# Scans of a fused image kernel: differences on four quarters of TensorE, paired transposes, scores in a bank of their own, group work placed earlier

## What was changed

- `differences`: the second half of the heads takes its operands from the opposite partitions, so that the four products of a unit go (row half, column half) (0,0), (1,1), (1,0), (0,1) instead of (0,0), (1,1), (0,0), (1,1); one wait and one increment a unit in place of two. For that the pieces are also copied to the opposite partitions (`crossed`, 2 more DMAs a group), the spread takes 4 DMAs instead of 2, and rows and masks are laid out anew.
- `turn` and `take_turned`: two transposes (one chunk of both orders) every other unit in one bank, and three ScalarE copies for both, instead of one transpose and three copies in each unit.
- The scores get a PSUM bank for themselves.
- The group's sums, first cut and `beyond` are done up to two units before the former place, partly in the group before; cut, spread and crossing follow one unit or so earlier than before.
- `xdt` has 4 buffers instead of 2, and GpSimd forms it two units ahead instead of one.

```diff
-        xdt, toff = (S.sb2(n, [128, DI]) for n in ("xdt", "toff"))
+        xdt, toff = S.sb2("xdt", [128, DI], NX), S.sb2("toff", [128, DI])
+        crossed = S.sb2("crossed", [128, GROUP, SIDE], dtype=BF16)
-        AHEAD = 4
-        bct = S.sb2("bct", [128, 2, 128], AHEAD)
+        AHEAD = 2
+        bct = S.sb2("bct", [128, 2, PAIRS, 128], AHEAD)
-        misc_ps = [S.ps(f"misc{P}", [128, 512]) for P in range(PAIRS)]
+        turn_ps, score_ps = S.ps("turn", [128, 512]), S.ps("score", [128, 512])
...
             for n in range(UNITS):
                 P, c = unit(n)
                 keep(n)
+                if n + X_AHEAD < UNITS:
+                    step_in(n + X_AHEAD)
                 if n + 1 < UNITS:
-                    step_in(n + 1)
                     to_end(n + 1)
...
+            def turn(c):
+
+                after(pe, bct_ready, c)
+                for P in range(PAIRS):
+                    wait_loaded(pe, c * PAIRS + P)
+                    ins = pe.transpose(turn_ps[:, P * 128:(P + 1) * 128], buffer(bz, c * PAIRS + P).rearrange("p t n -> p (t n)"), ident[:])
+                ins.then_inc(turned, 1)
...
-                pe.wait_ge(spread_in[g % 2], (g // 2 + 1) * 2 * 16)
-                for half in range(2):
-                    after(pe, e_ready, 2 * n + half - 1)
-                    hs = slice(half * HALF_HEADS, (half + 1) * HALF_HEADS)
-                    for d in range(2):
-                        not_seen = unseen[part(d)].unsqueeze(1).to_broadcast([HALF, HALF_HEADS, SIDE])
-                        pe.matmul(diff_ps[d * HALF:d * HALF + SIDE, half, 0:HALF_E], own[part(d)], not_seen, start=True, stop=False)
-                    for d in range(2):
-                        rows = slice(d * HALF, d * HALF + ROWS)
-                        ins = pe.matmul(diff_ps[d * HALF:d * HALF + SIDE, half, 0:HALF_E], cut[g % 2][rows, x], spread[g % 2][rows, hs, x], start=False, stop=True)
-                    ins.then_inc(differed, 1)
+                pe.wait_ge(spread_in[g % 2], (g // 2 + 1) * SPREADS * 16)
+                after(pe, e_ready, 2 * n)
+                for half, d in ACROSS:
+                    at = d ^ half
+                    not_seen = unseen[part(at), half].unsqueeze(1).to_broadcast([HALF, HALF_HEADS, SIDE])
+                    pe.matmul(diff_ps[d * HALF:d * HALF + SIDE, half, 0:HALF_E], own[part(at)], not_seen, start=True, stop=False)
+                for half, d in ACROSS:
+                    at = (d ^ half) * HALF
+                    rows, hs = slice(at, at + ROWS), slice(half * HALF_HEADS, (half + 1) * HALF_HEADS)
+                    ins = pe.matmul(diff_ps[d * HALF:d * HALF + SIDE, half, 0:HALF_E], (cut, crossed)[half][g % 2][rows, x], spread[g % 2][rows, hs, x], start=False, stop=True)
+                ins.then_inc(differed, 1)
...
             sums_along(0)
             turn(0)
-            turn(1)
             sums(0)
+            sums_along(1)
...
-                if n // GROUP + 1 < NG:
-                    if n % GROUP == 0:
-                        sums_along(n // GROUP + 1)
-                    if n % GROUP == 2:
-                        sums(n // GROUP + 1)
-                if n + 2 < UNITS:
-                    turn(n + 2)
+                if n % GROUP == ALONG_AT and n // GROUP + 2 < NG:
+                    sums_along(n // GROUP + 2)
+                if n % GROUP == 2 and n // GROUP + 1 < NG:
+                    sums(n // GROUP + 1)
+                if n % PAIRS == 0 and n + PAIRS < UNITS:
+                    turn(n // PAIRS + 1)
                 within(n)
...
                 if g + 1 < NG:
                     if n % GROUP == 0:
-                        cut_first(g + 1)
-                    if n % GROUP == 1:
                         cut_second(g + 1)
                     if n % GROUP == 2:
+                        spread_pieces(g + 1)
                         decays(g + 1)
                     if n % GROUP == 3:
-                        spread_pieces(g + 1)
-                if g + 2 < NG and n % GROUP == 5:
+                        cross_pieces(g + 1)
+                if n % GROUP == ALONG_AT and g + 2 < NG:
+                    cut_first(g + 2)
+                if n % PAIRS == 0 and n + PAIRS < UNITS:
+                    take_turned(n // PAIRS + 1)
+                if g + 2 < NG and n % GROUP == 4:
                     copy_rates(g + 2)
...
-                if n // GROUP + 1 < NG:
-                    if n % GROUP == 0:
-                        beyond(n // GROUP + 1)
-                    if n % GROUP == 2:
-                        cut_pieces(n // GROUP + 1)
+                if n % GROUP == ALONG_AT + 1 and n // GROUP + 2 < NG:
+                    beyond(n // GROUP + 2)
+                if n % GROUP == 1 and n // GROUP + 1 < NG:
+                    cut_pieces(n // GROUP + 1)
```

More of the change, by code:

```diff
@@ L1202, in __init__ @@
     def __init__(self, S):
-        self.all = S.sb("scan_masks", [128, SUMS * 128 + 2 * SIDE + 2 * HEADS + 2])
+        self.all = S.sb("scan_masks", [128, SUMS * 128 + 3 * SIDE + 2 * HEADS + 2])
         self.loaded = S.sem("scan_masks_in")
         at = SUMS * 128
-        self.own, self.unseen = (self.all[:, at + k * SIDE:at + (k + 1) * SIDE] for k in range(2))
-        at += 2 * SIDE
+        self.own, self.unseen = self.all[:, at:at + SIDE], self.all[:, at + SIDE:at + 3 * SIDE]
+        at += 3 * SIDE
         self.pattern, self.one_row = (self.all[:, at + k * HEADS:at + (k + 1) * HEADS] for k in range(2))
@@ L1263, in scans @@
         bz = [S.sb2(f"bz{P}", [128, 2, 2, NS], NBUF) for P in range(PAIRS)]
+        NX, X_AHEAD = 4, 2
         HP2 = HP // 2
@@ L1272, in scans @@
         ROWS = CUT_ROWS + PIECES
+        HALF_CUT = CUT_ROWS // 2
+        SPREADS = 6
         spread = S.sb2("spread", [128, HEADS, GROUP, SIDE], dtype=BF16)
@@ L1275, in scans @@
         first_piece, second_piece, beyond_first = S.sb("first_piece", [128, GQ], BF16), S.sb("second_piece", [128, GQ], BF16), S.sb("beyond_first", [128, GQ])
-        own, unseen = (S.sb(n, [128, SIDE], BF16) for n in ("own", "unseen"))
+        own, unseen = S.sb("own", [128, SIDE], BF16), S.sb("unseen", [128, 2, SIDE], BF16)
+        crossed = S.sb2("crossed", [128, GROUP, SIDE], dtype=BF16)
         NE, E_AHEAD = 3, 2
@@ L1297, in scans @@
         yd_ps = S.ps("yd", [128, 512])
-        G = 128
         warm, blank = S.sem("warm"), S.sem("blank")
@@ L1309, in scans @@
         ds_in, d_sum, skipped, first_blank, rates_blank, visited = (S.sem(n) for n in ("ds_in", "d_sum", "skipped", "first_blank", "rates_blank", "visited"))
[L1310 to L1313, removed]
+        turned, bct_ready = S.sem("turned"), S.sem("bct_ready")
+        (xdt_ready, xdd_ready, m_ready, off_ready, toff_ready, kept_ready,
+         st_ready, s_ready, yd_ready, y_ready, g_ready) = (
+            S.sem2(n) for n in ("xdt_ready", "xdd_ready", "m_ready", "off_ready", "toff_ready", "kept_ready",
+                                "st_ready", "s_ready", "yd_ready", "y_ready", "g_ready"))
         ahead.stage(S)
         AHEAD_AT = 6
+        ALONG_AT = GROUP - 2
         BLANKS = PAIRS + 3
@@ L1427, in load_rates @@
                 after(sp, summed, g - 1)
-                after(sp, copied, g - 1)
+                after(sp, copied, 2 * (g - 1))
                 c = g * CHUNKS
@@ L1502, in step_in @@
                 wait_loaded(pool, n)
-                done(pool, yd_ready, n - PAIRS)
+                done(pool, yd_ready, n - NX)
                 at = DI + P * HEADS
                 steps = buffer(u, n)[:, at:at + HEADS].unsqueeze(2).to_broadcast([128, HEADS, HP])
-                pool.tensor_tensor(heads(xdt[P][:]), heads(buffer(u, n)[:, 0:DI]), steps, ALU.mult).then_inc(xdt_ready[P], 1)
+                pool.tensor_tensor(heads(xdt[n % NX][:]), heads(buffer(u, n)[:, 0:DI]), steps, ALU.mult).then_inc(xdt_ready[P], 1)
             def to_end(n):
@@ L1514, in to_end @@
                 to_the_end = decay(n, LATER).unsqueeze(1).unsqueeze(3).to_broadcast([128, 2, HEADS, HP2])
-                pool.tensor_tensor(xdd[P][:].rearrange("p t (h c) -> p t h c", h=HEADS), halves(xdt[P]), to_the_end, ALU.mult).then_inc(xdd_ready[P], 1)
+                pool.tensor_tensor(xdd[P][:].rearrange("p t (h c) -> p t h c", h=HEADS), halves(xdt[n % NX]), to_the_end, ALU.mult).then_inc(xdd_ready[P], 1)
             def keep(n):
@@ L1540, in add_first @@
                 pool.tensor_tensor(toff[P][:], toff[P][:], first[P][batch % 2][:, c % 2], ALU.add).then_inc(added[P], 1)
-            step_in(0)
+            for n in range(X_AHEAD):
+                step_in(n)
             to_end(0)
@@ L1563, in _ @@
             QUARTERS = ((0, 0), (1, 1), (0, 1), (1, 0))
[L1565 to L1570, removed]
+            ACROSS = ((0, 0), (0, 1), (1, 0), (1, 1))
+            def turn(c):
[4 more added lines that the diff above has]
+                ins.then_inc(turned, 1)
             def sums(g):
@@ L1578, in sums_along @@
             def sums_along(g):
```

(80 more changed lines are left out.)

## The program it belongs to

```python
dA = dt * A;  Acum = cumsum(dA, axis=-1)            # in a chunk
Lmat = where(tri, exp(Acum[:, None] - Acum[None, :]), 0)
xdt = x * dt
Y_diag = einsum('bcqhn,bcshn,bchqs,bcshp->bcqhp', C, B, Lmat, xdt)
states = einsum('bcqhn,bchq,bcqhp->bchpn', B, exp(Acum[-1] - Acum), xdt)
S_next = exp(Acum[-1]) * S + states
Y_off = einsum('bcqhn,bchpn,bchq->bcqhp', C, S, exp(Acum))
y = Y_diag + Y_off + x * D
```

## Baseline

| | |
|---|---|
| median of 3 runs | 1075.36 us (1072.95 to 1078.49) |
| profiled execution | 1069.15 us, span of its slowest core 1067.3 us |
| spans of the cores | 1057.0 to 1067.3 us |
| mean granted clock of the dies | 0.928 and 0.927 |
| busy share of the span | PE 84%, PEld 71%, DVE 60%, ACT 48%, POOL 47% |
| scans stage | from about 620 us to about 990 us of the span |

### Its profile

The page is one execution under the profiler, slowest core; times in us unless marked ns, Lnnn a source line. Parts: engine busy times, 40 slices in busy tenths (PEclk is TensorE's granted clock), DMA queues, the critical chain, the costliest instruction groups (busy, mean ns, idle before and its releaser), DMA issues. The chain is left out here.

```text
span 1067.3 us, 31531 instructions; the slowest of 8 cores (1057.0 to 1067.3 us)
## 1 busy us (share of the span) xinstructions
PE 897.4 (84%) x12794; PEld 761.9 (71%) x12794; DVE 640.7 (60%) x1073; ACT 515.7 (48%) x1072; POOL 504.1 (47%) x543
## 2 busy tenths in 40 slices
PE   2199999497997896899985189999999999999297
PEld 1177777497997794588775178888888888887176
DVE  1622222001213672688898468888888888898495
ACT  2134444253343331577986345555555555554375
POOL 2310000000000503566451379999999989899350
PEclk9999999698897896999998589999999999999599
DMA  9356687768841200134365745456665766662782
GB/s 181 80 176 180 196 188 191 226 161 212 220 135 24 87 1 9 69 95 148 121 186 145 189 108 139 130 159 181 190 183 154 188 185 182 175 186 81 203 217 60
DMA packets 150678, 158.59 MB, mean 149 GB/s; under 512 B 72037, under 2 KB 144437, under 8 KB 148598
## 3 DMA queue, kind: packets, MB, share of 16 engines
q1 hardware_dynamic: 144998, 140.96, 49.2%
q10 hardware_dynamic: 5536, 15.61, 5.4%
HBM read 96.91 MB, written 65.25 MB: 152 GB/s over the span
## 5 line engine op out<-in xcount | busy, mean ns | idle before, releaser
L1726 ACT ACTIVATE sc_e<-sc_ps_diff 128x336 f32<-128x336 f32 x224 | 89.2, 448 | 163.3 <-PE sc_ps_diff L1605 163.0
L1643 PE MATMUL sc_ps_yd<-sc_xdt,sc_m 64*56 64x32 f32 x5376 | 161.7, 214 | 3.9 <-issue 2.3
L1643 PEld LDWEIGHTS sc_ps_yd<-sc_xdt,sc_m 64*56 64x56 f32 x5376 | 148.6, 128 | 18.6 <-issue 5.1
L105 POOL TENSOR_TENSOR mo_gl<-space,mo_gh 96x1344 fp32r<-96x1344 f32 x1 | 4.4, 4417 | 231.6 <-ACT mo_gh L698 231.6
L1515 POOL TENSOR_TENSOR sc_xdd<-sc_xdt,sc_ecum 128x384 f32<-128x384 f32 x112 | 100.3, 896 | 22.9 <-ACT sc_ecum L1718 8.2
L655 DVE TENSOR_TENSOR space<-tp_ps_tp,space 96x448 f32<-96x448 f32 x42 | 23.5, 613 | 138.6 <-PE tp_ps_tp L610 137.8
L1506 POOL TENSOR_TENSOR sc_xdt<-sc_u 128x384 f32<-128x384 f32 x112 | 94.4, 843 | 23.6 <-PE sc_ps_yd L1643 21.7
L645 ACT COPY tp_o<-tp_ps_op 56x896 f32<-56x896 f32 x36 | 59.4, 1650 | 89.8 <-PE tp_ps_op L600 89.8
L1795 DVE TENSOR_TENSOR sc_m<-sc_e,sc_ps_misc 128x672 f32<-128x672 f32 x112 | 94.3, 842 | 9.9 <-PE sc_ps_misc L1612 9.9
L1524 POOL TENSOR_TENSOR sc_kept<-sc_state,sc_ecum 128x384 f32<-128x384 f32 x112 | 93.8, 838 | 0.0
L916 POOL TENSOR_TENSOR si_u<-si_u,si_part 128x448 f32<-128x448 f32 x56 | 66.4, 1186 | 47.3 <-ACT si_part L1001 41.9
(11 more groups left out here) (224 smaller groups left out, 2336.8 us busy)
## 6 DMA issues: line engine op xcount, KB each, us to landing
sc_u<-u SPq DMA_DIRECT2D x112, 178.5 KB
y<-sc_y SPq DMA_DIRECT2D x56, 168.0 KB
first<-sc_y SPq DMA_DIRECT2D x52, 168.0 KB
sc_first<-first SPq DMA_DIRECT2D x52, 168.0 KB
so_y<-y SPq DMA_DIRECT2D x22, 336.0 KB, 9.3
toeplitz<-tables SPq DMA_DIRECT2D x56, 126.0 KB
gated_w<-pr_xo SPq DMA_DIRECT2D x56, 126.0 KB
gated_h<-pr_xo SPq DMA_DIRECT2D x56, 126.0 KB
```

The source lines that it names most:

```text
L1643: ins = pe.matmul(yd_ps[half * HALF:half * HALF + SIDE, cols], m_[P][rows, h], xdt[P][rows, cols], start=True, stop=True)
L1726: act.activation(e[n % NE][:, hs].rearrange("p h q -> p (h q)"), diff_ps[:, half, 0:HALF_E], ACT.Exp).then_inc(e_ready, 1)
```

## Expected

TensorE bounds the scans, then GpSimd sets the pace: 0.19 us less a unit over 112 units gives 21 us, minus 3 us for a longer start, so 18 us less, 1057 us; 8 times in 10 between 1045 and 1069.

## Measured

Run time went up by 1.7%.

The changed kernel is slower: 1093.0 us (median of 5), against 1073.0 us of the kernel before beside it; ratio 1.017, 95% interval 1.014 to 1.021. The ratio leaves out one execution of the changed kernel in which one die was longer than the other at a lower granted clock. The slowest core of the profiled execution, core 0, took 1091.2 us, 24 us more than the slowest before; the eight cores, 1057 to 1067 us before, now lie between 1070 and 1091 us.

The account below looks back on a forecast made before the run.

Parts of the forecast that it names:

- PE is the bound: In the scans before the change, TensorE bounds: busy 78.58 of 80 us, against GpSimd 71.73 and VectorE 69.26.
- differences fall from 0.58 to about 0.29 us a unit: Difference products on PE: bf16 products on four quarters overlap as the state products do, 0.29 us less a unit.
- The rival that four bf16 streams would not overlap: Differences: four bf16 streams into two row halves don't overlap, PE stays at 3.2 us a unit, 1078 us; no separate chance.
- PE's work of 2.87 us a unit: TensorE in the scans: its work falls from 3.23 to about 2.87 us a unit through differences and paired transposes.
- Pairing the transposes saves 0.07 us a unit: Transposes on PE: pairing saves the drain ahead of every second one, some 0.07 us a unit.
- GpSimd then sets the pace at 3.10 us a unit, 21 us less in all: Scans: GpSimd's 2.95 us stay and engines wait on each other, 3.10 us a unit, 0.19 less over 112 units.
- GpSimd's wait before `xdt` goes with four buffers: GpSimd in the scans: its wait for the `within` products before `xdt`, 14.0 us in 87 units, goes.
- Six DMAs for two cost only at the start, 3 us: Start of the stage: earlier second-group sums, rates and cuts, plus six small DMAs for two, lengthen it by 3 us.
- The clock was taken as given: TensorE's granted clock in the scans: the forecast had no term for it; it read 1.00 before.

## Looking back

### Why the prediction was wrong

**The cause.** The change lost because TensorE, though it had less work, was made to stand, and most pauses of 1.5 us and more (47 of 62) were followed by several microseconds at half clock. In the mean of the cores the scans grew by 12 us, from 364.3 to 376.3. Among the cores of the changed kernel their length is 358 us plus 0.5 times the time at 1.2 GHz (a line through eight cores, correlation 0.87): the 35.9 us at 1.2 GHz cost 18 us. PE stood 32.2 us a core for 5.1 before, 27 us more. The work taken off TensorE then gave back some 33 us, 0.3 us a unit; that is an estimate, what is left of the sum. The metric takes the slowest core, which had 58 us at 1.2 GHz (29 us lost) and scans of 389 us, for 365 on the slowest core before. The Trainium skill, in "TensorE: Matmul & The Clock Gate", section "HAM oscillation — how this bites in real kernels", tells of a kernel whose waits for data throw the clock to half again and again, and counts half of the low time as lost. The trace agrees, with 0.5.

**Where the pauses come from, first.** Four DMA issues of 0.76 us each were put on ScalarE ahead of the exponential of the decay sums and of the copies of two transposes. That held ScalarE for 2.5 us in each group, and PE for 1.5 us before the scores, 22 us of waits a core for 2.5 before. With only that call moved behind the copies ("late issues" below), the kernel took 1076.3 us, 1.003 of before instead of 1.017. The same hold put into the kernel before, with none of the rest of the change, made it 4.3% slower, with 54 us a core at 1.2 GHz.

**Second.** Once that wait was gone, 18 to 24 us a core of pauses with no releaser were left, 2.6 us before. They are waits for PE's own instructions: every such pause above 0.4 us stands at the same place of a block of 256 instructions, and 480 of 524 end 1.3 to 1.7 us behind the landing of a 16 KB packet of the instruction queue. With three quarters of the load bytes of the two largest input streams left out they fell from 18.4 to 5.8 us, the clock didn't fall in the scans, and the kernel took 1055.4 us, against 1065.0 us of the kernel before with the same smaller loads. The Trainium skill, in "Runtime: NRT & Kernel Launch", section "Instruction fetch mechanics", describes the stream as fetched in blocks of 16 KiB, 256 instructions, by a DMA queue of the sequencer, and the cost of a block boundary as mostly hidden. The spacing and the size of the packets agree; hidden it was in the kernel before, not here. Why the packets come late is not shown. That they queue behind data fits: with the late issues the next packet started 2.05 us after PE had entered a block, in the mean, and 1.69 us with the smaller loads. But no run moved the fetch itself, and a run with the transfers issued by SyncE and the differences back on two quarters had 10.8 us of such pauses at nearly the pace of the kernel before, which stays unexplained.

**Step by step.**
- PE is the bound, and differences fall from 0.58 to about 0.29 us a unit: right; 0.33 us measured. The rival that four bf16 streams would not overlap fell. PE's work of 2.87 us a unit came out too: 2.89 us (309.0 of 335 us busy) in the run with late issues and smaller loads.
- Pairing the transposes saves 0.07 us a unit: low. From the last differences' slot to the next product two transposes took about 0.47 us, for 0.36 each before, 0.12 us less a unit.
- GpSimd then sets the pace at 3.10 us a unit, 21 us less in all: this step failed. In the changed kernel a unit took 3.39 us in the mean (376.3 / 111, from the first unit's start to the last's), and PE's pauses and half clock set it, not GpSimd. The step held only where the pauses were short and the clock stayed up: with late issues and smaller loads a unit took 3.13 us and GpSimd was busy 319.6 of 335 us. The gain there was 13.4 us of 360.9, 3.25 to 3.13 us a unit.
- GpSimd's wait before `xdt` goes with four buffers: only in part. It was 12.5 us for 21.7 in the changed kernel, and 1.6 us with late issues and smaller loads. What the prediction left out is that each of these operations got longer, 893 ns for 843, and 953 ns there.
- Six DMAs for two cost only at the start, 3 us: the start did move, by 4.3 us in the mean (first `within` products at 626.0 for 621.7). Left out was what an issue takes on the engine that issues it, in every group, and what stands behind it.
- The clock was taken as given, since it read 1.00 in the stage. It stayed there while PE hardly paused, 5.1 us a core; with 32.2 us of pauses it was at half for 35.9 us a core.

### What to carry to other kernels

A DMA issue is work of the engine that issues it (0.76 us for these on ScalarE): place it behind whatever another engine waits for, as one moved call here was worth 1.4%. When the change makes a TensorE-bound stage cheaper for TensorE, ask what it will wait for then, and expect a stretch at half clock behind a pause of some 1.5 us or more. Here that and the pauses took more than the whole gain. A pause that waits for nothing in the profile can be a wait for instructions: count them between two such pauses (256 here), and look when the instruction queue's packets land. Compare the granted clock and the length of the stage on all cores, since the slowest sets the time.

### What the runs showed of the hardware

- A set of four bf16 products of 336 columns, one on each quarter, held PE for 0.17 us (two sets for 0.33), and a set of two for 0.14 to 0.15: the four quarters work at once.
- Pauses of PE of 1.1 to 2.0 us were enough for the clock to fall to 1.2 GHz in the changed kernel, though PE was busy for nearly all the rest. Not each of them did it, and the same kernel had 25 us of it on one core and 58 us on another.
- TensorE stopped for up to 3.2 us inside a run of products with no wait, always at the same place of a block of 256 instructions, mostly 1.3 to 1.7 us behind the landing of a 16 KB instruction packet. The kernel before, at 3.28 us a unit, showed 2.6 us of it a core, the changed one with the hold removed, at 3.25 us, 18.4 us, and less data traffic brought it down to 5.8 us.
